# Attention's value product of a vision block regrouped from twelve steps to nine rounds, with its calls moved

**Profile.** One profiled execution on the slowest core, in us unless ns is written; L12 is line 12 of the kernel. 1 busy time (PEld: TensorE's weight loads), 2 busy tenths in 40 slices (PEclk: granted clock), 3 DMA queues, 4 the chain that ended last, 5 costly groups with the idle time before them and its releaser, 6 DMA issues. The chain is left out here.

```text
span 836.4 us, 19090 instructions
## 1 busy us (share of the span) xinstructions
PE 740.5 (89%) x6704; PEld 563.4 (67%) x6704; DVE 458.4 (55%) x1387; ACT 360.3 (43%) x894; POOL 307.9 (37%) x659
## 2 busy tenths in 40 slices
PE   6296799999999999999999999999985699999990
PEld 3265578778777777777777777777773546666660
DVE  0936464774764765765765765777375542113341
ACT  1224055555554554554555555554432043443320
POOL 0200027327326326426416416512200174316774
PEclk9587589999999999999999999999996689999996
DMA  8100000000000000000000000000095076423331
GB/s 264 23 1 1 0 2 2 1 3 1 3 2 2 2 2 2 2 2 2 2 2 2 2 2 2 2 2 3 3 332 185 13 214 181 132 91 110 109 90 33
DMA packets 27641, 38.20 MB, mean 46 GB/s; under 512 B 7611, under 2 KB 20032, under 8 KB 27552
## 3 DMA queue, kind: packets, MB, share of 16 engines
q0 software_dynamic: 5888, 17.18, 7.3%
q1 hardware_dynamic: 17440, 15.61, 5.9%
q10 hardware_dynamic: 4224, 4.19, 1.4%
HBM read 27.67 MB, written 10.22 MB: 45 GB/s over the span
## 5 line engine op out<-in xcount | busy, mean ns | idle before, releaser
L726 ACT ACTIVATE prob<-sc 128x512 f32<-128x512 f32 (+3 forms) x384 | 176.0, 490 | 138.6 <-PE sc L594 126.3
L759 POOL TENSOR_SCALAR_AFFINE_SELECT prob<-prob 128x128 f32<-128x128 f32 x256 | 71.2, 295 | 267.1 <-ACT prob L726 265.0
L803 DVE CUSTOM_DVE_ANT_0 mxp<-mxp,mask_qk 128x512 f32<-128x512 f32 (+3 forms) x256 | 121.3, 513 | 54.8 <-PE mxp L573 54.4
L569 PE MATMUL mxp<-khi,qhi 48*128 48x512 f32 (+3 forms) x384 | 146.8, 382 | 3.1 <-DVE qlo L791 1.5
L590 PE MATMUL sc<-qhi,khi 50*128 50x512 f32 (+3 forms) x384 | 145.3, 378 | 1.9 <-DVE qhi L834 1.7
L573 PE MATMUL mxp<-khi,qlo 48*128 48x512 f32 (+3 forms) x384 | 134.3, 350 | 0.0
L571 PE MATMUL mxp<-klo,qhi 48*128 48x512 f32 (+3 forms) x384 | 134.1, 349 | 0.0
L592 PE MATMUL sc<-qlo,khi 48*128 48x512 f32 (+3 forms) x384 | 132.9, 346 | 0.0
L594 PE MATMUL sc<-qhi,klo 48*128 48x512 f32 (+3 forms) x384 | 132.3, 345 | 0.0
L806 DVE TENSOR_REDUCE pmax<-mxp 128x1 f32<-128x512 f32 x128 | 85.7, 686 | 39.1 <-PE mxp L573 38.8
L632 PE MATMUL acc<-prob,vst 128*32 128x128 f32 x2304 | 106.6, 277 | 0.0
(11 more groups left out here) (229 smaller groups left out, 1318.7 us busy)
## 6 DMA issues: line engine op xcount, KB each, us to landing
gu<-in_guT SPq DMA_DIRECT2D x8, 512.0 KB, 7.4
rows_r<-att SPq DMA_DIRECT2D x23, 128.0 KB, 2.6
xT<-in_xT SPq DMA_DIRECT2D x4, 512.0 KB, 7.6
xin<-in_x SPq DMA_DIRECT2D x4, 512.0 KB, 10.4
dn<-in_dnT SPq DMA_DIRECT2D x8, 256.0 KB, 8.1
rows_y<-att ACTq DMA_DIRECT2D x4, 512.0 KB, 5.8
rows_y<-h ACTq DMA_DIRECT2D x4, 512.0 KB, 6.9
yb<-rows_y,gidx POOLq DMA_INDIRECT x46, 4.0
```

The costliest lines, as they stand in the source:

```text
L569: pe.matmul(out, qhi[own, r, q], khi[own, r, keys], start=True, stop=False)
L726: act.activation(prob[:, u, lo:W], sc[u % BANKS][:, lo:W], ACT.Exp, scale=SCALE).then_inc(exp_done, 1)
L759: pool.affine_select(out=block, in_=block, compare_op=ALU.is_ge, fill=0.0, base=0, pattern=[[1, P]], channel_multiplier=-1).then_inc(causa ...
L803: dve.tensor_tensor_reduce(out=chunk, in0=chunk, in1=mask_qk[:, W - w:W], scale=1.0, scalar=LOWEST, op0=ALU.add, op1=ALU.max, accum_out=ro ...
```

**Timings so far.**

- time, median of 3 (lowest to highest): 838.65 us (836.39 to 839.08)
- the profiled execution: its time, its span: 838.19 us, 836.4 us
- TensorE matmuls busy in the span: 740.5 us (89%)
- weight loads of TensorE, VectorE, ScalarE, GpSimd busy: 563.4, 458.4, 360.3, 307.9 us
- granted TensorE clock, mean over the span: 0.934 of full speed
- value matmuls (line 632): 2304 records of 277 ns mean, from 114.6 to 603.0 us of the span, 106.6 us busy

**Computes.**

```python
q = jnp.concatenate([q_content, q_rope], axis=-1)          # 16 + 32 wide
k = jnp.concatenate([k_content, k_rope], axis=-1)
scores = jnp.einsum('bhqd,bhkd->bhqk', q, k) * scale
scores = jnp.where(causal[None, None], scores, -jnp.inf)
attn = jax.nn.softmax(scores, axis=-1)
out = jnp.einsum('bhqk,bhkd->bhqd', attn, v)
h = h + out.reshape(Bx, Tx, N_HEAD * HEAD_DIM) @ W_o
```

**Change tried.** The 36 matmuls of a head's value product are dealt to nine rounds of four, one for each quarter of `acc`. Quarter w works first on query tile w of the first half (w + 1 matmuls) and then on query tile 3 - w of the second half (8 - w matmuls), nine in all. A round waits for the latest exponential of its four matmuls, and for the masks of all diagonal blocks up to that one. By NEEDS, rounds 0 to 4 wait for blocks 0, 4, 5, 6 and 7, and rounds 5 to 8 for blocks 8, 9, 10 and 11. The four calls now hold 3, 2, 3 and 1 rounds. `V0` moves from behind `Y5` to stand right ahead of `V1`, the second transposes of keys and queries change place with value calls (in the slots of even heads `B1` moves from ahead of `V2` to behind `V3`), and in the first slot `P1` comes ahead of `V2`. The division on VectorE writes its two halves separately, the second with its tiles reversed. The token mixer and the experts are untouched.

```diff
-VALUES = ((0, 4), (4, 6), (6, 9), (9, NS))
+TURNS = [[(0, i, kt) for kt in range(i + 1)] + [(1, 3 - i, kt) for kt in range(8 - i)] for i in range(4)]
+ROUNDS = len(TURNS[0])
+NEEDS = [max(ST.index((c, kt, max(0, kt - 4 * c) * P)) for c, i, kt in (TURNS[w][r] for w in range(4))) for r in range(ROUNDS)]
+VALUES = ((0, 3), (3, 5), (5, 8), (8, ROUNDS))
 NV = len(VALUES)
-GROUP_OF = [v for v, (lo, hi) in enumerate(VALUES) for u in range(lo, hi)]
+GROUP_OF = [next(v for v, (lo, hi) in enumerate(VALUES) if lo <= min(u, ROUNDS - 1) < hi) for u in range(NS)]
...
 ORDERS = (
-    "Y2 M1 O0 A0 a0 Y3 Y4 Y5 B0 V0 b0 Y6 Y7 Y8 M0 P0 V1 A1 a1 Y9 Y10 Y11 B1 V2 b1 P1 V3 N0 N1",
-    "Y2 M1 P2 O0 Y3 Y4 Y5 P3 V0 Y6 Y7 Y8 M0 P4 V1 P5 Y9 Y10 Y11 P6 V2 P7 V3 N0 N1",
-    "Y2 M1 O0 A0 a0 Y3 Y4 Y5 B0 V0 b0 Y6 Y7 Y8 M0 V1 A1 a1 Y9 Y10 Y11 B1 V2 b1 V3 N0 N1",
-    "Y2 M1 O0 Y3 Y4 Y5 V0 Y6 Y7 Y8 M0 V1 Y9 Y10 Y11 V2 V3 N0 N1",
+    "Y2 M1 O0 A0 a0 Y3 Y4 Y5 B0 b0 Y6 Y7 Y8 M0 P0 V0 V1 A1 a1 Y9 Y10 Y11 P1 V2 V3 B1 b1 N0 N1",
+    "Y2 M1 P2 O0 Y3 Y4 Y5 P3 Y6 Y7 Y8 M0 P4 V0 V1 P5 Y9 Y10 Y11 P6 V2 P7 V3 N0 N1",
+    "Y2 M1 O0 A0 a0 Y3 Y4 Y5 B0 b0 Y6 Y7 Y8 M0 V0 V1 A1 a1 Y9 Y10 Y11 V2 V3 B1 b1 N0 N1",
+    "Y2 M1 O0 Y3 Y4 Y5 Y6 Y7 Y8 M0 V0 V1 Y9 Y10 Y11 V2 V3 N0 N1",
 )
...
                 def values(h, v):
...
-                    for u in range(*VALUES[v]):
-                        c, kt, lo = ST[u]
-                        pe.wait_ge(exp_done, h * NS + u + 1)
-                        if u in DIAGONAL:
-                            pe.wait_ge(causal, h * ND + DIAGONAL.index(u) + 1)
-                        for i in range(lo // P, 4):
-                            last = pe.matmul(acc[32 * i:32 * i + 32, c * P:(c + 1) * P], vst[:, n % 2, kt, j, :],
-                                             prob[:, u, i * P:(i + 1) * P], start=(kt == 0), stop=(kt == 4 * c + i))
+                    for r in range(*VALUES[v]):
+                        pe.wait_ge(exp_done, h * NS + NEEDS[r] + 1)
+                        pe.wait_ge(causal, h * ND + sum(u <= NEEDS[r] for u in DIAGONAL))
+                        for w in range(4):
+                            c, i, kt = TURNS[w][r]
+                            last = pe.matmul(acc[32 * w:32 * w + 32, c * P:(c + 1) * P], vst[:, n % 2, kt, j, :],
+                                             prob[:, c * 4 + kt, i * P:(i + 1) * P], start=(kt == 0), stop=(kt == 4 * c + i))
                     last.then_inc(av_done, 1)
...
                 def divide(h):
...
-                    dst = att[:, b * BT:(b + 1) * BT, (g * J + j) * CON:(g * J + j + 1) * CON]
-                    dve.tensor_tensor(dst, o[:, :, 0:CON], rcp[:].rearrange("p (t a) -> p t a", a=1).to_broadcast([P, BT, CON]),
-                                      ALU.mult).then_inc(att_ready, 1)
+                    cols = slice((g * J + j) * CON, (g * J + j + 1) * CON)
+                    over = rcp[:].rearrange("p (t a) -> p t a", a=1)
+                    dve.tensor_tensor(att[:, b * BT:b * BT + 4, cols], o[:, 0:4, 0:CON], over[:, 0:4].to_broadcast([P, 4, CON]), ALU.mult)
+                    dve.tensor_tensor(att[:, b * BT + 4:(b + 1) * BT, cols][:, ::-1], o[:, 4:8, 0:CON],
+                                      over[:, 4:8].to_broadcast([P, 4, CON]), ALU.mult).then_inc(att_ready, 1)
```

**After the run.** Change in run time: -2.5%.

| | before | after |
|---|---|---|
| time, median (lowest to highest) | 838.15 us (836.39 to 839.08) | 816.85 us (815.68 to 819.02) |
| ratio, 95% interval | | 0.9751 (0.9724 to 0.9779) |
| span of the profiled execution | 836.4 us | 814.0 us |
| matmuls of TensorE busy | 740.5 us | 722.1 us |

The kernel became 21.3 us faster. The page's groups of instructions show the value matmuls after (busy us, mean ns of one, idle before them): the same 2304 records, 85.8 us busy, where they had been 106.6 us.

What follows compares the result with a forecast made beforehand. TensorE was taken to bound the attention. The terms, 838.6 - 21 - 4 + 5 + 7 + 2, gave about 828 us, set at 826 us for some projection-bank waits going too; range 815 to 834 us.

Steps and rivals of the forecast that it cites:

- A step costs the same with one matmul or four: Value product on TensorE: a step costs 0.22 us whatever it holds, so twelve becoming nine saves 21 us over 32 heads.
- The join of V0 with V1: First two value calls made one: saves some 0.12 us a head of the call's fixed part, 4 us.
- Waits for the last blocks in third and fourth slots: Value rounds come up before the last masks end: some 0.3 us lost in each of 16 slots, 5 us.
- Late masks in second slots: GpSimd, late by its arranging, delays masks that V2 now needs: about 1 us lost in 7 slots, 7 us.
- Queries transposed last: Late query transposes make VectorE late for the next maxima: an estimated 2 us lost.
- Waits for the projection bank: Some TensorE waits for the bank of projections should go too, lowering the forecast from about 828 to 826 us.
- The other side: VectorE, behind late queries, and GpSimd's masks stall TensorE 1 us in every slot, ending near 843 us; slower given 0.06.

**Why the prediction was right in direction and range, and too small in size.**

Measured: 838.15 to 816.85 us, 21.3 us faster. The forecast was 826 us, about 12.6 us faster, with a range of 815 to 834 us.

**The main cause.** Two things together make the gain: nine rounds in place of twelve steps, which take 0.66 us from each of the 32 slots (21 us) before waits, and a new order of events, which takes 1.9 us from a group of four slots by itself and lets most rounds come late enough for their blocks. A slot is the work of one head, and its period is the time from one output transpose to the next. The sum of four slot periods fell from 63.42 to 60.52 us. With the new order and the old twelve steps it was 61.48 us, so the order brings 1.94 of the 2.90 us, and the rounds on top of it 0.96, as 1.68 of their 2.64 us are lost in waits for late masks. The medians divide it nearly in halves (838.46, 828.23 and 816.85 us), but they hold what the clock ahead of the attention moves from run to run. The nine rounds in the old order took 834.88 us, only 3.6 us less, because their waits ate the rest.

**A step costs the same with one matmul or four: held.** The prediction priced a step at 0.22 us from value calls of three steps that took 0.86 us with 24 matmul records and with 12 (two records for a matmul), and took off 3 x 0.22 x 32 = 21 us. With the nine rounds in the old order, the period of a third slot, where no round has to wait, fell from 14.24 to 13.58 us, exactly 0.66 us, and in the changed kernel the busy time of the value matmuls fell from 106.6 to 85.8 us. With the same matmuls issued one quarter of the output rows after the other, they were busy for 124.8 us: what is saved is idle quarters, not work. The Trainium skill, page "TensorE: Matmul & The Clock Gate", section "Why this matters for your kernels", says of small outputs that placing each at its own 32 partitions lets them land in distinct column groups and run concurrently; this trace agrees, with records of one round that start 7 ns apart in the four quarters, and 109 ns apart within one.

**The join of V0 with V1: nearly right in three slots of four, too low in the fourth.** The prediction put the joining of the first two value calls at 0.12 us a slot, 4 us. With twelve steps in the new order the fourth slot's period fell from 12.30 to 11.96 us, 0.34 us, and nothing but the join differs there. In the other three the call had stood behind a transpose or a projection, and there it is worth 0.14 us: apart it holds TensorE for 1.01 us from its start to the next instruction's, joined it adds 0.87 us. In 32 slots that makes 6 us. The fourth slot pays at both ends of the call: ahead of it TensorE goes 0.32 us from one score product to the first value matmul, where product follows product by 0.22 us, and behind it the first score product takes 0.50 instead of 0.39 us. The Trainium skill, page "TensorEngine Tiling (Array Packing)", section "Tiling Modes", states that a change of tiling mode drains TensorE; the traces agree so far as 0.34 us go where two changes of matmul shape fall away and 0.14 us where one does, though no run here separates a drain from the rest of a call's cost.

**Joins and places that were not priced.** The last two value calls, `V2` and `V3`, also became one in the first slot (two calls of three steps hold TensorE for 0.82 and 0.79 us, one call of six for 1.45, so 0.16 us). In the third slot the query transposes behind the value call cost 0.12 us less than ahead of it: with twelve steps in the new order the two together take 2.24 us from the last score product to the next, and 2.36 before. That is some 2 us in all.

**Waits for the last blocks in third and fourth slots: held.** About 0.3 us in 16 slots, 5 us, was forecast for value matmuls that come up before the last mask. Four rounds took 1.40 us there and 1.08 us where blocks were ready: 0.32 us.

**Late masks in second slots: held.** About 1 us in 7 slots was forecast, because GpSimd is late with its masks there. The second slot's period is 17.66 us with twelve steps in the new order and 18.04 us with nine rounds, 0.38 us longer where 0.66 us should have gone: 1.04 us. GpSimd arranges two projections there before it reaches the masks of the last three score blocks, and TensorE stands idle for 0.83 us of it.

**Queries transposed last: mis-sized.** The new order transposes the next heads' queries behind the value call. The cost to VectorE was put at 2 us. In 15 slots the transposes of the maxima wait 0.39 us for a bank that VectorE has not read yet, 5.8 us in the list of waits; they start 0.30 us later for it, so it costs 4.5 us. With these transposes put back to their old places that wait is gone.

**Waits for the projection bank: the term that was most mis-sized.** The prediction allowed 2 us for them. The list of waits of the kernel before has 7.0 us of a projection (`P1`, in the first slots) behind the low queries (1.0 us in each of 7 slots), 2.2 us of the key transposes and 1.3 us of the later projections behind ScalarE; after, 1.0 us is left of these: 9.5 us gone. The rows were there to be read, but the prediction looked at the steps and not at the list of TensorE's waits. In part this gain is the other side of the loss to VectorE: with the second query transposes and `P1` put back the kernel took 821.24 us, a difference from 816.85 us that the intervals (ratios 0.9766 to 0.9841 and 0.9724 to 0.9779 to the kernel before) do not settle; by the periods it is 0.41 us in a group of four.

**The sum.** With measured sizes the terms close on the periods. In a group of four slots the gains are 2.64 us for the rounds, 0.76 for the joins of `V0` with `V1`, 0.28 for what was not priced, and 1.49 for the bank (1.0 us of `P1`, and 0.24 and 0.25 us that the small waits behind ScalarE held TensorE in the second and the first slot). Given back are 0.65 us for last blocks, 1.04 for late masks and 0.60 for the maxima. That leaves 2.88 us, and 63.42 - 60.52 is 2.90. Over all slots it is some 40 us gained and 17 given back, about 23 us, against 21.3 us between the medians. In the profiled execution 1.5 us of the difference lies in the last slot (last section); the rest is within what the clock ahead of the attention moves from run to run. Gains were put too low by some 13 us, most of it the bank's, and losses by some 3. These errors offset each other in part, and the width of the range held the time.

**The other side did not come.** The prediction's case for a slower kernel was that late masks and a late VectorE stall TensorE by 1 us in every slot, near 843 us. That price was real only in the second slots (1.04 us); elsewhere these waits were 0.3 to 0.4 us each.

**What to carry to other kernels.**

Where an accumulation step can fill four quarters of TensorE's output rows, count rounds and not matmuls, and then look at what each round needs: a fuller round mixes an early block with a late one, and its saving is paid out only if the call is moved behind the late block. Price a call of another matmul shape by its own neighbours, in each place where it stands: here a join was worth 0.34 us between score products and 0.14 us behind a transpose. Before moving work, read the list of waits of the bounding engine in the kernel as it is: a move can take such a wait away, and can put another in its place.

**What was not expected of the hardware.**

```profile
571.00:572.00 1.00, 1.00 (x6) 0.77 (x5) 0.00 (x0) 0.90 (x2) 0.00 (x0) 1.00 0.00 0
572.00:573.00 1.00, 1.00 (x6) 0.81 (x5) 0.00 (x0) 0.90 (x2) 0.00 (x0) 1.00 0.00 0
573.00:574.00 1.00, 1.00 (x4) 0.42 (x2) 0.00 (x0) 0.60 (x2) 0.00 (x0) 0.55 0.00 0
...
575.00:576.00 1.00, 1.00 (x28) 0.92 (x20) 0.00 (x0) 0.00 (x0) 0.22 (x1) 0.50 0.00 0
```

The last slot took 10.72 us there, and 9.22 us with the same events at full clock in the kernel with the query transposes put back: 1.5 us. The clock fell in that slot in two other profiled executions too, of the twelve steps in the new order and of the rounds one quarter after the other, and in none of the three in which `V0` stands apart from `V1` (9.83 or 9.84 us each). The run of score products is longer where `V0` is joined, but the kernel with the transposes put back has the same long run and kept its clock, so the cause stays open.
